# Residual rows in five homes, one gate eviction on VectorE, and the whole shared expert behind the expert tiles

**Profile.** How to read it: one execution, slowest core, us unless ns; L and a number is a source line. 1 busy time by engine, 2 the same in 40 slices (tenths; PEclk the granted TensorE clock), 3 DMA queues, 4 the chain that set the end, 5 groups by cost and what they waited for, 6 DMA issues and landing times. The chain is left out here.

```text
span 1604.8 us, 25391 instructions; the slowest of 8 cores (1566.2 to 1604.8 us)
## 1 busy us (share of the span) xinstructions
PE 1379.9 (86%) x8364; PEld 702.9 (44%) x8364; DVE 816.7 (51%) x1442; ACT 561.8 (35%) x934; POOL 367.6 (23%) x429
## 2 busy tenths in 40 slices
PE   3898999899998878869658989999999999987950
PEld 2344444444544434434346444545445555443520
DVE  5534544655645645655345773444334444331896
ACT  5643424345335435463257231212112212211310
POOL 0000100001010000001000024445444455424561
PEclk9999999999999979989867999999999999999985
DMA  9466899799999765878943257975976867799898
GB/s 232 145 117 115 151 119 144 119 132 134 156 125 144 145 131 119 154 162 141 154 114 136 83 213 233 314 264 140 316 243 192 277 195 195 243 278 335 257 320 297
DMA packets 102751, 300.29 MB, mean 187 GB/s; under 512 B 42528, under 2 KB 43040, under 8 KB 96096
## 3 DMA queue, kind: packets, MB, share of 16 engines
q0 software_dynamic: 54912, 183.49, 54.7%
q1 hardware_dynamic: 47712, 115.18, 22.8%
HBM read 483.80 MB, written 110.62 MB: 370 GB/s over the span
## 5 line engine op out<-in xcount | busy, mean ns | idle before, releaser
L1228 DVE TENSOR_TENSOR SCR<-SIL,H 128x512 bf16<-128x512 f32 x95 | 65.3, 687 | 285.1 <-PE H L1454 245.2
L465 POOL DMA_DIRECT2D wb<-w_img x96 | 49.3, 516 | 670.7 <-PE PS_SO L712 395.2
L1454 PE MATMUL H<-WS,SCR 128*128 128x512 bf16 x752 | 170.0, 379 | 2.2 <-ACT SCR L1296 1.8
L735 PE MATMUL PS_PV<-WS 128*128 128x512 bf16 x520 | 119.1, 382 | 0.0
L1310 ACT ACTIVATE SIL<-H 128x512 f32<-128x512 f32 x95 | 56.7, 597 | 162.2 <-PE H L1454 139.9
L528 DVE SCALAR_TENSOR_TENSOR ACC<-ACC,SM,PS_PV 128x1024 f32<-128x1024 f32 x56 | 71.7, 1280 | 74.1 <-PE PS_PV L735 73.8
L1454 PE MATMUL H<-XF,SCR 128*128 128x512 bf16 x448 | 102.7, 383 | 5.8 <-DMA XF<-wb 4.5
L1454 PEld LDWEIGHTS H<-WS,SCR 128*128 128x128 bf16 x752 | 71.6, 98 | 80.1 <-issue 2.5
L735 PE MATMUL PS_PV<-VP,WS 128*128 128x512 bf16 x424 | 96.1, 379 | 0.0
L712 PE MATMUL PS_SO<-WS,Q 128*128 128x512 bf16 x360 | 88.6, 403 | 0.0
L494 DVE TENSOR_REDUCE SM<-PS_SO 128x1 f32<-128x1024 f32 (+1 forms) x42 | 50.9, 1211 | 70.8 <-PE PS_SO L712 70.6
(11 more groups left out here) (240 smaller groups left out, 2550.7 us busy)
## 6 DMA issues: line engine op xcount, KB each, us to landing
wb<-w_img POOLq DMA_DIRECT2D x96, 512.0 KB, 10.7
WS<-x_seq SPq DMA_DIRECT2D x42, 512.0 KB, 8.2
ys_d<-APRS SPq DMA_DIRECT2D x40, 512.0 KB
ys_d<-XF SPq DMA_DIRECT2D x39, 512.0 KB
STG<-x_seq SPq DMA_DIRECT2D x19, 512.0 KB, 8.6
XOWNF<-x_own SPq DMA_DIRECT2D x18, 512.0 KB, 7.9
out<-ACC SPq DMA_DIRECT2D x16, 512.0 KB
WS<-x_own SPq DMA_DIRECT2D x8, 512.0 KB, 3.9
```

The costliest lines, as they stand in the source:

```text
L465: g.dma_start(dst, src).then_inc(cv_done, 16)
L735: ins = t.matmul(PS_PV[:, half * 512:(half + 1) * 512], PTS[:, lo: lo + 128], vslice(p, kt, half * 512, 512), start=(kt == 0), stop=(kt == ...
L1228: v.tensor_mul(two(AB, i, 512), sil(i), H3[i % 2][:, :]).then_inc(h_mul, 1)
L1454: ins = t.matmul(ps_h[:, :], two(XT, x, 1024)[:, dch * 128:(dch + 1) * 128], WB[b % 4][:, off + dch * 512: off + (dch + 1) * 512], start=( ...
```

**Old kernel.**

| what | us |
|---|---|
| median of 3 runs (lowest to highest) | 1596.68 (1593.45 to 1598.53) |
| the profiled execution's own time | 1606.32 |
| its span, slowest core 7 (all cores 1566.2 to 1604.8) | 1604.8 |
| TensorE busy | 1379.9 (86%) |
| VectorE busy | 816.7 (51%) |
| ScalarE busy | 561.8 (35%) |
| GpSimd busy | 367.6 (23%) |
| mean granted TensorE clock of core 7 | 0.936 |

**Task.**

```
x = x + attn(layernorm(x))     # softmax(x qk x^T / 32, causal) x ov
x = x + ffn(layernorm(x))

def ffn(x):                    # 16 experts, top 4 in the 2 best groups of 4
    scores = softmax(x @ gate_w.T)
    indices, weights = top4(mask_to_best_2_of_4_groups(scores))
    y = sum over the 4 chosen: weight * (silu(x @ w1[e]) * (x @ w3[e])) @ w2[e]
    z = (silu(x @ ws1) * (x @ ws3)) @ ws2      # shared expert, inner width 1024
    return y + z
```

**Patch.** The residual rows go to five places: XOWNF, the columns of Q from 0, 8 and 10 slots on (free once those slots' last job is done), and the staging buffer STG2. Each place has its own semaphore, and the loads are issued earlier. In the gate, the eviction of the low half moves from ScalarE to VectorE. `NFS` goes from 8 to 0: nothing of the shared expert runs in gate, routing or sort, and 32 items instead of 16 stand behind the expert tiles. The combines and the loads of the shared rows are paced anew. One reduction in the routing becomes two additions, and the first norm no longer waits for the gate's weights and tables.

```diff
-NFS = 8
+NFS = 0
+OWN_IN = ["x", "q0", "x", "q0", "x", "q0", "x", "x", "x", "q8", "x", "q8", "q10", "x", "q8", "stg"]
+OWN_TURN = [OWN_IN[:m + 1].count(OWN_IN[m]) for m in range(NSLOT)]
+OWN_PREV = [max([q for q in range(m) if OWN_IN[q] == OWN_IN[m]], default=-1) for m in range(NSLOT)]
...
-    events += [((finish_at(m) + 4.2, 2, m), "own") for m in range(NSLOT)]
+    for m in range(NSLOT):
+        free = finish_at(OWN_PREV[m]) + 5.3 if OWN_PREV[m] >= 0 else 0
+        events.append(((max(free, min(finish_at(m) + 1.2, len(JOBS) - 3.5 + 0.5 * (m - 13))), 2, m), "own"))
...
+        def own_row(m):
+            if OWN_IN[m] == "x":
+                return b3(XOWNF[:, :], 128)
+            if OWN_IN[m] == "stg":
+                return b3(STG2[:, :], 128)
+            at = int(OWN_IN[m][1:]) * 64
+            return b3(Q[:, :].bitcast(F32), NT // 2)[:, :, at:at + 128]
...
                 elif what == "own":
-                    w.wait_ge(f_add, n)
                     w.wait_ge(u_norm, NFRONT)
-                    s.dma_start(XOWNF[:, :], x_own[n]).then_inc(f_in, 16)
+                    w.wait_ge(f_add, OWN_PREV[n] + 1)
+                    if OWN_IN[n] == "q0":
+                        w.wait_ge(qk_done, last_job(1) + 1)
...
+                    s.dma_start(own_row(n), b3(x_own[n], 128)).then_inc(f_in[OWN_IN[n]], 16)
...
             def fov(m):
-                w.wait_ge(f_in, 16 * (m + 1))
+                w.wait_ge(f_in[OWN_IN[m]], 16 * OWN_TURN[m])
                 w.wait_ge(f_mm, m + 1)
-                v.tensor_add(acc(m), XOWNF[:, :], S[:, :]).then_inc(f_add, 1)
+                v.tensor_add(b3(acc(m), 128), own_row(m), b3(S[:, :], 128)).then_inc(f_add, 1)
...
-                if n in (6, 12, 18):
-                    rows(NTILE + 5 + (n - 6) // 6)
+                if n >= 18 and (n - 18) % 4 == 0 and NTILE + 5 + (n - 18) // 4 < NX:
+                    rows(NTILE + 5 + (n - 18) // 4)
...
+            def lo_evict(m):
+                w.wait_ge(t_lo, m + 1)
+                v.tensor_copy(xlo(m % 2), LOP[:, :]).then_inc(t_loev, 1)
...
             for m in range(NSLOT):
                 if m + 1 < NSLOT:
                     split(m + 1)
+                lo_evict(m)
                 if m >= 1:
                     take_logits(m - 1)
-                if m >= NSLOT - EARLY:
-                    mul(m - (NSLOT - EARLY))
...
-            step(v.reduce_sum(SELF[:, :], ONEHOT[:, :].rearrange("p (k x) -> p x k", k=TOPK), axis=AX.X))
-            v.tensor_copy(SELB[:, :], SELF[:, :]).then_inc(r_sel, 1)
+            step(v.tensor_add(SELF2, ONEHOT[:, 0:2 * GT], ONEHOT[:, 2 * GT:4 * GT]))
+            v.tensor_add(SELB[:, :], SELF2[:, 0:GT], SELF2[:, GT:2 * GT]).then_inc(r_sel, 1)
...
                 if i >= NTILE + 5:
-                    combine(3 * (i - NTILE - 4))
+                    combine(min(3 * (i - NTILE - 4), TOPK * (NFS + (i - NTILE) // 2)))
...
             def evac(m):
...
-                w.wait_ge(t_lo, m + 1)
-                s.copy(xlo(m % 2), LOP[:, :]).then_inc(t_loev, 1)
...
             for m in range(NSLOT):
-                if m % 4 == 0:
-                    shared_down(m // 4)
                 sort(m)
-            for tt in range(4, NFS):
-                shared_down(tt)
```

More of the change, by code:

```diff
@@ L303, in build_program @@
         pt_done, pt_ev, pv_done, ac_done = sem("pt_done"), sem("pt_ev"), sem("pv_done"), sem("ac_done")
-        f_in, f_rl, f_norm, f_mm, f_add = sem("f_in"), sem("f_rl"), sem("f_norm"), sem("f_mm"), sem("f_add")
+        f_rl, f_norm, f_mm, f_add = sem("f_rl"), sem("f_norm"), sem("f_mm"), sem("f_add")
+        f_in = {buf: sem(f"f_in_{buf}") for buf in ("x", "q0", "q8", "q10", "stg")}
         f_bn, f_tp, f_tev = sem("f_bn"), sem("f_tp"), sem("f_tev")
@@ L342, in rows_free @@
                 w.wait_ge(qk_done, FIRST[3] + 2)
+                w.wait_ge(f_add, 6)
             elif p >= 2:
@@ L417, in att_sync @@
                 elif what == "own":
-                    w.wait_ge(f_add, n)
                     w.wait_ge(u_norm, NFRONT)
-                    s.dma_start(XOWNF[:, :], x_own[n]).then_inc(f_in, 16)
+                    w.wait_ge(f_add, OWN_PREV[n] + 1)
+                    if OWN_IN[n] == "q0":
+                        w.wait_ge(qk_done, last_job(1) + 1)
+                    elif OWN_IN[n] == "q8":
+                        w.wait_ge(qk_done, last_job(9) + 1)
+                    elif OWN_IN[n] == "q10":
+                        w.wait_ge(qk_done, last_job(11) + 1)
+                    elif OWN_IN[n] == "stg":
+                        w.wait_ge(u_norm, NUNIT)
+                    s.dma_start(own_row(n), b3(x_own[n], 128)).then_inc(f_in[OWN_IN[n]], 16)
                 else:
@@ L805, in build_program @@
         WIX = sb("WIX", [128, NTILE], I32)
-        MS, SELF, ONEHOT, SELB = LOG, EXPS, XLO[:, 0:TOPK * GT], XLO[:, 1024:1024 + GT]
+        MS, SELF2, ONEHOT, SELB = LOG, EXPS[:, :].bitcast(BF16), XLO[:, 0:TOPK * GT], XLO[:, 1024:1024 + GT]
         SMALL = XLO[:, 1280:2048].bitcast(F32)
@@ L918, in build_program @@
         NHB = 2 * NFS
-        EARLY = 4
         def ffn_sync(s):
@@ L1104, in ffn_vector @@
             step(v.reduce_max(GMAX[:, :], b3(GSC[:, :], 4), axis=AX.X))
-            mul(4)
             mine = spread(GMAX[:, 0:1], (4, NSLOT), (1, 4), (0, 4))
@@ L1116, in ffn_vector @@
             step(v.tensor_tensor(b3(MS[:, :], 4), b3(GSC[:, :], 4), _bcast(GSEL[:, :], 4), ALU.mult))
-            mul(5)
             for m in range(NSLOT):
@@ L1120, in ffn_vector @@
             step(i)
-            mul(6)
             for m in range(NSLOT):
@@ L1126, in ffn_vector @@
             step(v.tensor_copy(IDXF, IDX8))
-            mul(7)
             for k in range(TOPK):
@@ L1132, in ffn_vector @@
             step(i)
-            mul(8)
-            step(v.reduce_sum(SELF[:, :], ONEHOT[:, :].rearrange("p (k x) -> p x k", k=TOPK), axis=AX.X))
-            v.tensor_copy(SELB[:, :], SELF[:, :]).then_inc(r_sel, 1)
-            mul(9)
+            step(v.tensor_add(SELF2, ONEHOT[:, 0:2 * GT], ONEHOT[:, 2 * GT:4 * GT]))
+            v.tensor_add(SELB[:, :], SELF2[:, 0:GT], SELF2[:, GT:2 * GT]).then_inc(r_sel, 1)
             w.wait_ge(r_rank, 1)
@@ L1144, in ffn_vector @@
             step(v.tensor_tensor(END, START, TE, ALU.add))
-            mul(10)
             wrow, wsame = WIXF[:, 0:NTILE], WIXF[:, NTILE:2 * NTILE]
@@ L1157, in ffn_vector @@
             v.tensor_copy(WIX[:, :], wrow).then_inc(r_wix, 1)
-            mul(11)
-            mul(12)
             w.wait_ge(r_wix, 1)
@@ L1172, in ffn_vector @@
             v.tensor_copy(POSI[:, :], POSF).then_inc(r_pos, 1)
-            for k in range(13, NHB):
-                mul(k)
             def hot(m):
@@ L1186, in ffn_vector @@
                 hot(m)
-                if m % 4 == 3:
-                    zadd(m // 4)
             w.wait_ge(sort_mm, NSLOT)
@@ L1196, in ffn_vector @@
             step(v.reduce_sum(CK[:, :], b3(PROD[:, 0:TOPK * GT], 16), axis=AX.X))
-            for tt in range(4, NFS):
-                zadd(tt)
             def xev(i):
@@ L1252, in norm @@
                 w.wait_ge(t_split, 2 * (m - 1))
-                w.wait_ge(gw_split, 2)
-                w.wait_ge(t_const, 2)
+                if m >= 1:
+                    w.wait_ge(gw_split, 2)
+                    w.wait_ge(t_const, 2)
                 s.activation(scr(lane), acc(m), AF.Identity, scale=rstd[:, m:m + 1],
@@ L1275, in ffn_scalar @@
                 evac(m)
-                if m >= NSLOT - EARLY:
-                    silu(m - (NSLOT - EARLY))
             w.wait_ge(r_log, 1)
@@ L1286, in token_values @@
                 s.activation(dst[:, :, NTILE:2 * NTILE], b3(src, NTILE), AF.Identity, scale=float(m)).then_inc(tokv, 1)
-            for k in range(EARLY, NHB):
+            for k in range(NHB):
                 silu(k)
@@ L1399, in ffn_tensor @@
                     logits(m - 1)
-                if m >= NSLOT - EARLY:
-                    shared_up(m - (NSLOT - EARLY))
             logits(NSLOT - 1)
@@ L1410, in sort @@
                 i.then_inc(sort_mm, 1)
-            for k in range(EARLY, 10):
-                shared_up(k)
             ranks()
-            for k in range(10, NHB):
-                shared_up(k)
             for m in range(NSLOT):
-                if m % 4 == 0:
-                    shared_down(m // 4)
                 sort(m)
-            for tt in range(4, NFS):
-                shared_down(tt)
             def tp_x(i):
```

**Effect.** Slower: a run takes 2.1% more time than it did.

The changed kernel takes 1631.88 us (median of 4 runs, 1627.24 to 1635.98), the kernel before 1597.61 us beside it: a ratio of 1.0213, 95% interval 1.0185 to 1.0242, so 34 us slower; whether the loss is over 2% the interval leaves open. The experiments ran on two other chips, where the kernel before took 1603 and 1607 us with more scatter; ratios are therefore compared, and "us" worked out from a ratio is that ratio's distance from 1, times 1598 us. In some executions the cores of one die show a lower granted clock and take longer, whatever the kernel; the ratios leave these out.

A forecast was written before the change was run, and what follows sets the result against it. TensorE was taken to bound the expert stage, the three places changed being bounded otherwise. Attention -23, gate and routing -18, items behind the experts +55 gave +14 us, shaded to +11: 1608 us, range 1584 to 1632.

The forecast's parts named there:

- Sixteen more items cost 87 us: Behind the expert tiles: 16 more shared items of 5.41 us each, 87 us lost.
- a late product on ten pairs 13 us: Shared items: four combines follow even items' addition instead of three, next product some 1.3 us late, 13 us over ten pairs.
- the hidden gathers give 45 us back: End of kernel: the added items hide the final gathers; of 55 us after the last matmuls about 10 remain.
- Routing gives back 21 us: Routing: shared blocks no longer hold TensorE and the sort loses four additions of 1.3 us; 21 us gained.
- The gate ends 3 us later: Gate: VectorE's added eviction, less the last four slots' shared blocks, ends the stage about 3 us later than before.
- The eviction alone: Gate loop: the low eviction joins the subtraction on VectorE, adding a 0.7 us copy per slot, an estimate from attention.
- the four shared blocks that went: Gate: the last four slots lose their shared blocks, which offsets part of the eviction; net about 3 us later.
- Early rows give 23 us: Attention: residual rows in homes of their own end VectorE's waits for rows; 23 us gained.
- 15 of the two waits at attention's end: Attention's end: VectorE's row waits of 12.19 and 12.83 us both go; 15 us of those 25 counted as gain.
- 8 from earlier ones: Earlier in attention: five shorter VectorE waits for rows go, 8 us gained.
- Shaded by 3 us for a shorter final chain: Whole sum: +14 us lowered to +11 for a shorter chain at the kernel's end.
- The rival named: Row waits also idled TensorE in mid-attention and no stall per pair appears: near 1585 us; chance of faster 0.28.

**Why the direction was right and the size wrong.**

The forecast was 1608 us, 10 us slower; measured were 1631.88, 34 us slower. That this is inside the range of 1584 to 1632, by 0.1 us, is luck: the sum was 23 us short.

The main cause of the loss is the move of eight slots' shared expert from gate, routing and sort to behind the expert tiles. With that work put back, and with it the old pace of the combines, the kernel is 0.6% faster than before (0.9939) although all other edits stay; the move alone is 2.8%, 44 us. With half of the shared expert left out, the two prices stand side by side: 59 us behind the tiles and 16 us among the routing by the timed runs, 56 and 24 to 26 by the median profiled core. Among the routing it had run on a TensorE that otherwise waits for VectorE's small steps: without it, TensorE is busy for 21 of the 62 us from 878 us on (core 1).

*Sixteen more items cost 87 us, a late product on ten pairs 13 us, and the hidden gathers give 45 us back.* Right in mechanism and nearly in size. From the 79th tile's product to the last shared product the median core takes 98.9 us more, cores without other stalls 105 us, and the tail shrinks by 47.2 us. An item was taken at 5.41 us, the distance of one from the next; items alternate, and a pair of them takes 11.2 us, so that sixteen are 90 us. The late product was read rightly from the rows of before: an even item's addition and four combines of 1.37 us do not fit beside the next product. It was priced at 1.3 us a pair and is 1.5 (12.7 against 11.2 us). With two combines on every item the kernel comes down from 2.1% to 0.6% over before; so of the move's 44 us 16 by the trace, and 24 by the times, were the pace and not the place.

*Routing gives back 21 us.* Right: 23.1 us on the median core.

*The gate ends 3 us later.* It takes 3.4 us less. The eviction alone adds 6.7 us to the gate (62.1 against 55.4 us with it back on ScalarE; 0.5 us a slot, where the forecast had 0.7), and the four shared blocks that went took some 7 to 10 us out (65.5 us before against those 55.4, and 69 to 70 against 62.1 with the eviction on VectorE), where the forecast had 8; the eviction is the term that was sized too large, 11 us for 6.7. Taken alone, the eviction on VectorE is a loss in the gate.

*Early rows give 23 us: 15 of the two waits at attention's end, 8 from earlier ones.* This is the step that failed: the gate's first operation comes only 5.8 us sooner on the median core. The two waits did go. Counted on each core from the start of GpSimd's drain, 0.1 us from its last issue of a load, VectorE's last operation comes 59.9 us later before and 46.9 after in the median (57.5 to 61.6 and 46.7 to 47.7 over the cores): 13 us won, near the forecast's 15. But the gate's first operation comes 62.0 us after it before and 56.0 after: of the 13 us, 6 arrive.

The stage ends with a barrier of all engines, and the forecast took VectorE for the only late arrival. GpSimd reaches the barrier when its drain ends, 50 to 57 us behind its last issue on every core of both kernels. Before, the drain ended some 4 us ahead of VectorE (810.3 against 814.4 us in the median, and ahead on all eight cores); after, it ends behind VectorE on all eight (808.1 against 804.1). So VectorE stopped being the last arrival once 4 us were taken from it. The drain in turn ends 4.6 to 5.5 us behind the last packet of GpSimd's own DMA queue, on each of the 64 cores profiled in these runs: GpSimd is late by the loads that it has issued, not by its instructions. This is read from the traces; no run moved those loads. The kernel before showed two rows of it that the forecast did not use, its wait up to the barrier and, in the view of DMA issues of its core 1 (last number: us from issue to landing), the large loads that GpSimd issues at the end:

```profile
POOL ONES L949 <- POOLq L777: 60.3, 1, 60.3
```

```profile
WS<-w_img POOLq DMA_DIRECT2D x2, 2048.0 KB, 38.2
```

The first row alone says only that GpSimd stood idle until the barrier, not that it was late.

The 8 us from earlier waits are not shown at all. The waits went, but GpSimd's last issue, which follows the attention's jobs, came at 754.7 us before and 756.9 after in the median. On the other chips it came at 753.7 us with the one buffer and at 747.0 to 753.1 with the early rows, while the cores of one kernel lie 11 to 28 us apart. With 5.8 us in place of 23 the sum of the forecast rises by 17 us.

*Shaded by 3 us for a shorter final chain.* The chain behind the last matmuls came out as said: about 10 us were to remain, and 9.4 to 9.5 remain on every core, of 55.3 to 58.8 before. The shade is within a microsecond of the table too (45 and 3 us, where the tail shrinks by 47.2), so it is not what made the sum short.

What is left is the choice of core: the slowest stands 20 us over the median after, 11 before, and the forecast followed one core only. Part of this distance is stalls of single cores whose cause is open.

The rival named (waits for rows also idled TensorE, and no stall per pair, 1585 us) did not come: the stall is in every one of the ten pairs, and no earlier end of the jobs is shown.

**What to carry to other kernels.**

Ask of work on a busy engine what that engine does meanwhile in each place: here the same matmuls cost 16 to 26 us where TensorE waits for another engine and 56 to 59 us where it sets the pace. When a wait at the end of a stage is removed, look up who arrives second, every engine and every queue, and count no more than the distance to it. And spread side work evenly over the iterations of a pipeline; two and two cost nothing that the trace shows where none and four cost 1.5 us a pair.

**What the runs showed that was not expected.**

GpSimd's drain at the end of attention lasts 50 to 57 us behind the last DMA that it issued, in every kernel profiled here and on all cores. Its end follows the last packet of GpSimd's own DMA queue by 4.6 to 5.5 us, on all 64 cores: on core 1 after, that packet ends at 808.75 us and the drain at 813.44, and from 810 us until then the DMA engines moved nothing. What fills these last 5 us is open, and so is whether fewer or earlier loads would end the drain sooner, since no run tried it.

While the sixteen first gathers are issued (1420 to 1438 us on core 1 after), and up to some 5 us beyond, cores stall with nothing of the program to wait for, here core 1 after, item 83:

```profile
1437.11 0.69 DVE L1241 TENSOR_TENSOR SCR<-SIL,H 128x512 bf16<-128x512 f32 x1 [12.29 <-remote]
...
1443.68 1.01 ACT L1306 COPY SCR<-XTP 128x1024 bf16<-128x1024 bf16 x1 [15.47 <-remote]
```

Two items took 14.6 and 14.5 us there in place of 5.4. Six of the eight cores have such items in this profile and five in that of the kernel before (two of 11.5 and 10.1 us on its core 7); which cores differs from run to run. They make part of the slowest core's distance from the median. Its cause stays open.

TensorE's granted clock through gate and routing changed with the shared work gone. By stretch (us from the start, then length; busy times; the clock and DMA are the last three figures), first core 1 after, then core 7 before:

```profile
816.00:878.00 62.00, 40.46 (x640) 36.38 (x640) 41.21 (x68) 34.51 (x32) 1.01 (x1) 0.50 0.39 122
878.00:940.00 62.00, 21.04 (x128) 11.95 (x128) 41.12 (x132) 16.92 (x35) 13.63 (x13) 0.51 0.60 199
```

```profile
820.00:884.00 64.00, 52.28 (x709) 40.30 (x710) 35.39 (x55) 52.31 (x53) 0.53 (x1) 0.68 0.42 141
884.00:969.00 85.00, 79.67 (x442) 38.67 (x441) 60.04 (x159) 25.38 (x48) 13.62 (x13) 1.00 0.43 160
```

At the lower of its two levels (0.50) the ranks' 31 small matmuls take 2.0 us (1.60 and 0.44 above), where with the shared blocks around them they take 1.25 (0.85 and 0.40). That is under 1 us for the ranks; what the lower level cost the gate's transposes was not worked out.
